# Two attention layers in split precision: products with values in one block, and another order of the first steps

**Profiler page.** The page is one execution under the profiler, slowest core; times in us unless marked ns, Lnnn a source line. Parts: engine busy times, 40 slices in busy tenths (PEclk is TensorE's granted clock), DMA queues, the critical chain, the costliest instruction groups (busy, mean ns, idle before and its releaser), DMA issues.

```text
span 1297.5 us, 17537 instructions
## 1 busy us (share of the span) xinstructions
PE 1193.2 (92%) x6248; PEld 944.9 (73%) x6248; DVE 751.0 (58%) x1820; ACT 434.6 (33%) x760; POOL 407.6 (31%) x255
## 2 busy tenths in 40 slices
PE   6899999999999999999999999999999999996404
PEld 5778888888887888777777888888888888875201
DVE  6333333333333333476886666666666667678999
ACT  4543333333323343423232323232313232246304
POOL 4532222130313131340472525252535353220002
PEclk9999999999999999999999999999999999998757
DMA  6320202020202020010220202011010200000001
GB/s 203 114 81 1 81 0 81 0 73 8 73 8 73 8 73 1 10 57 1 82 73 9 73 9 72 8 44 37 15 65 0 81 0 35 1 3 1 0 0 65
DMA packets 45236, 52.56 MB, mean 41 GB/s; under 512 B 7568, under 2 KB 24592, under 8 KB 45200
## 3 DMA queue, kind: packets, MB, share of 16 engines
q1 hardware_dynamic: 44240, 51.02, 11.8%
q0 software_dynamic: 384, 1.05, 0.3%
q10 hardware_dynamic: 576, 0.02, 0.0%
HBM read 49.99 MB, written 2.10 MB: 40 GB/s over the span
## 4 chain that ended last, share of the span: by engine, by line
PE 83%; DVE 12%; ACT 2%; issue 1%; POOL 1%; DMA 0%; DVEq 0%; SPq 0%; ACTq 0%
PE ring L381 23%; PE ring L383 22%; PE ring L382 22%; PE ring L539 4%; PE scores L460 4%; DVE rot L1409 2%; DVE rot L1405 2%; PE scores L506 2%; PE scores L470 2%; DVE rot L1407 2%; PE ring L511 1%; POOL wo_lo L966 1%; PE scores L397 1%; DMA rot<-in_ctx_t 0%; DVE ring L1450 0%
## 5 line engine op out<-in xcount | busy, mean ns | idle before, releaser
L381 PE MATMUL ring<-wo_hi,o_hi 128*128 128x512 f32 x512 | 207.1, 405 | 3.1 <-POOL wo_lo L966 3.0
L381 PE MATMUL ring<-z_hi,wq_hi 128*128 128x512 f32 x512 | 203.5, 398 | 2.8 <-POOL wq_lo L975 2.8
L382 PE MATMUL ring<-wo_lo,o_hi 128*128 128x512 f32 x512 | 200.4, 391 | 0.0
L383 PE MATMUL ring<-z_hi,wq_lo 128*128 128x512 f32 x512 | 200.2, 391 | 0.0
L382 PE MATMUL ring<-z_lo,wq_hi 128*128 128x512 f32 x512 | 199.9, 390 | 0.0
L383 PE MATMUL ring<-wo_hi,o_lo 128*128 128x512 f32 x512 | 199.9, 390 | 0.0
L1147 DVE TENSOR_TENSOR x<-ring,x 128x512 f32<-128x512 f32 x128 | 88.4, 691 | 162.2 <-PE ring L383 162.1
L1004 POOL TENSOR_TENSOR probs<-probs,row_inv_sb 128x512 f32<-128x512 f32 x64 | 65.5, 1044 | 332.9 <-DVE row_inv_sb L1177 332.9
L798 ACT ACTIVATE o_hi<-ring 128x512 fp32r<-128x512 f32 x128 | 71.1, 597 | 272.0 <-PE ring L539 272.0
L1186 DVE TENSOR_TENSOR probs_t_lo<-scores,probs_t_hi 128x512 fp32r<-128x512 f32 x64 | 41.2, 686 | 172.7 <-ACT probs_t_hi L777 172.1
L1192 DVE TENSOR_TENSOR o_lo<-ring,o_hi 128x512 fp32r<-128x512 f32 x128 | 83.8, 687 | 79.5 <-ACT o_hi L798 79.3
(11 more groups left out here) (257 smaller groups left out, 2124.8 us busy)
## 6 DMA issues: line engine op xcount, KB each, us to landing
wq_raw<-in_wq SPq DMA_DIRECT2D x16, 1024.0 KB, 7.1
wo_raw<-in_wo SPq DMA_DIRECT2D x16, 1024.0 KB, 5.3
wk_raw<-in_wkv SPq DMA_DIRECT2D x8, 256.0 KB, 5.9
wv_raw<-in_wkv SPq DMA_DIRECT2D x8, 256.0 KB, 2.7
wk_raw<-in_wk SPq DMA_DIRECT2D x8, 256.0 KB, 7.3
wv_raw<-in_wv SPq DMA_DIRECT2D x8, 256.0 KB, 2.8
out_x<-x SPq DMA_DIRECT2D x8, 256.0 KB, 2.2
rot<-in_ctx_t SPq DMA_DIRECT2D x4, 256.0 KB, 6.0
```

Of the source, the lines that this page charges most:

```text
L381: pe.matmul(dst, hi_a[c], hi_b[c], start=(c == 0), stop=False)
L382: pe.matmul(dst, hi_a[c], lo_b[c], start=False, stop=False)
L383: last = pe.matmul(dst, lo_a[c], hi_b[c], start=False, stop=stop and c == n - 1)
```

**Timings so far.**

| | before |
|---|---|
| median of 3 runs | 1301.23 us |
| profiled execution, its own time | 1299.3 us |
| its span in the profile | 1297.5 us |
| TensorE matmul busy | 1193.2 us (92%) |
| VectorE busy | 751.0 us (58%) |
| ScalarE busy | 434.6 us (33%) |
| GpSimd busy | 407.6 us (31%) |
| mean granted TensorE clock | 0.97 |

**Reference program.**

```python
def attention(z, ctx, Wq, Wk, Wv, Wo):      # per group g: 4 query heads, 1 key head, 1 value head
    q, k, v = z @ Wq, ctx @ Wk, ctx @ Wv    # layer 0 adds biases; layer 1 turns q and k by
                                            # q * cos[pos] + rotate_half(q) * sin[pos], and masks
    attn = softmax(q @ k.T / sqrt(128))     # 64 x 64 for each sequence and head
    return (attn @ v) @ Wo                  # layer 0 adds bo

x = x + attention0(layernorm(x), ctx)
x = x + mixture_ffn(layernorm(x))
x = x + attention1(layernorm(x), ctx)
x = stream_mix(layernorm(x))                # 50 Sinkhorn iterations on 4 x 4 blocks
```

**Change tried.** In all steps but a layer's first and last, the output projections of tiles 2 and 3 move from between the two halves of the products with values to ahead of both. In both first steps, values are turned and split right behind the scores' turn, and probabilities are turned ahead of the last projection. In layer 0's first step the next key's product goes behind the scores, the two table turns lie together, and VectorE, not ScalarE, copies the sines. The last two tiles of z for the second half of the tokens use ring banks 2 and 3 instead of the scores' banks, and the first scores no longer wait for them. bo has a buffer of its own (so the load of wo waits for nothing), the bias for the second half is added later, wq is split ahead of the first z, and in the last group wo is split ahead of the products with values.

```diff
@@ -47,7 +47,7 @@
...
 RING = 6
-FOUR_BANKS = {0: (0, 1), 7: (3, 4)}
+FOUR_BANKS = {0: (0, 1), 1: (2, 3), 7: (3, 4)}
 FFN0_SET = GROUPS
...
@@ -79,6 +79,7 @@
...
         probs = sb("probs", [P, 2, HB, S])
+        bo_row = sb("bo_row", [P, D])
...
@@ -131,7 +132,7 @@
...
         pos_order, pos_ready, tables_ready = sem("pos_order"), sem("pos_ready"), sem("tables_ready")
-        tables_out, mask_done = sem("tables_out"), sem("mask_done")
+        cos_out, sin_out, mask_done = sem("cos_out"), sem("sin_out"), sem("mask_done")
...
@@ -209,7 +210,7 @@
         probs_flat = probs[:].rearrange("p a b k -> p (a b k)")
-        bias_rows = (wo_raw[:, 0, :], probs_flat[:, 0:D])
+        bias_rows = (bo_row[:], probs_flat[:, 0:D])
         gate_wide_sb = probs_flat[:, D:].rearrange("p (t n) -> p t n", n=P)
...
@@ -233,6 +234,13 @@
         table_rows = rot[:].rearrange("p a n -> p (a n)").rearrange("p (t n) -> p t n", n=2 * P)
+        def in_tiles(table, i):
+            return table[:].rearrange("d (p t) -> d t p", t=TILES)[:, HT * i:HT * i + HT, :]
+        def of_tiles(ap):
+            return ap.rearrange("d (t p) -> d t p", p=P)
         late_ctx = [tab[:].rearrange("p (c n) -> p c n", c=2) for tab in (cos, sin)]
...
@@ -328,7 +336,6 @@
...
                              mask.rearrange("b q k -> q b k")).then_inc(mask_in, 16)
-            sp.wait_ge(bias_added, TILES)
             load_wo(0, 0)
...
@@ -392,12 +399,15 @@
...
                         pe.wait_ge(z_split, HT * m + t - 1)
+                    if m == 1 and t == 2:
+                        pe.wait_ge(att[0]["qk_read"], 1)
+                        pe.wait_ge(att[0]["vt_out"], 1)
                     dst = turn_bank(m, t)
...
-            def project_qk(a, h, dst_of, new_set=None, previous=None, prologue=False):
+            def project_qk(a, h, dst_of, new_set=None, previous=None, prologue=False, keys=True, before_last=None):
...
@@ -413,10 +423,14 @@
...
                         pe.wait_ge(a["o_split"], previous + i)
+                    if before_last is not None and not keys and i == GH - 1:
+                        before_last()
                     split_product(dst_of(1 + i), chunks(wq_hi, tok(i)), chunks(wq_lo, tok(i)),
                                   chunks(z_hi, half(h)), chunks(z_lo, half(h))).then_inc(a["qk_ready"], 1)
-                if prologue and layer_of(a):
-                    norm_turn(5, (0, 1))
+                if not keys:
+                    return
+                if before_last is not None:
+                    before_last()
                 if new_set is not None:
...
@@ -450,7 +464,7 @@
...
                     if first:
-                        pe.wait_ge(z_split, HT * (4 * layer_of(a) + 2))
+                        pe.wait_ge(z_split, HT * (4 * layer_of(a) + 2) - (2 if tables_too else 0))
                     else:
...
@@ -476,21 +490,42 @@
...
                     pe.wait_ge(wv_lo_done, n + 1)
+                def turn_probs():
+                    for hp in range(2):
+                        pe.wait_ge(a["probs_ready"], s * 2 + hp + 1)
+                        for b in range(PAIRS):
+                            mm = pe.transpose(scores[:, hp, tok(b)],
+                                              probs[:, hp, 2 * b:2 * b + 2, :].rearrange("p b k -> p (b k)"), ident[:])
+                        mm.then_inc(a["pt_ready"], 1)
+                def turn_values():
+                    pe.wait_ge(a["vt_out"], s + 1)
+                    for b in range(PAIRS):
+                        mm = pe.transpose(bank(h, 6)[:, tok(b)], v_t[:, tok(b)], ident[:])
+                    mm.then_inc(a["vtr_ready"], 1)
                 if first:
...
                 elif not layer_of(a):
-                    pe.wait_ge(tables_out, 4)
+                    pe.wait_ge(sin_out, 2)
                 if not tables_too:
...
                     make_scores()
-                    if not layer_of(a):
-                        pe.wait_ge(ctx_lo_done, KC + 2)
-                        pe.wait_ge(a["vt_out"], 1)
+                if tables_too:
+                    pe.wait_ge(ctx_lo_done, KC + 2)
+                    split_product(bank(0, 1 + GH), chunks(wk_hi), chunks(wk_lo),
+                                  chunks(ctx_hi, half(1)), chunks(ctx_lo, half(1))).then_inc(a["qk_ready"], 1)
                 turn_scores()
+                if first:
+                    turn_values()
+                if tables_too:
+                    pe.wait_ge(z_split, HT * 2)
                 if last:
...
@@ -498,18 +533,12 @@
...
                     project_qk(a, 1 - h, lambda j: bank(h, j), new_set=(n + 1 if h else None),
-                               previous=(None if first else s * 4 - 4))
-                for hp in range(2):
-                    pe.wait_ge(a["probs_ready"], s * 2 + hp + 1)
-                    for b in range(PAIRS):
-                        mm = pe.transpose(scores[:, hp, tok(b)],
-                                          probs[:, hp, 2 * b:2 * b + 2, :].rearrange("p b k -> p (b k)"), ident[:])
-                    mm.then_inc(a["pt_ready"], 1)
-                pe.wait_ge(a["vt_out"], s + 1)
-                for b in range(PAIRS):
-                    mm = pe.transpose(bank(h, 6)[:, tok(b)], v_t[:, tok(b)], ident[:])
-                mm.then_inc(a["vtr_ready"], 1)
+                               previous=(None if first else s * 4 - 4), keys=not tables_too,
+                               before_last=(turn_probs if first else None))
+                if not first:
+                    turn_probs()
+                if not first:
+                    turn_values()
                 if not first and not last:
...
@@ -518,12 +547,13 @@
...
                     project_out(a, lambda j: bank(h, j), (0, 1))
-                if last:
-                    project_out(a, lambda j: bank(h, j), (2,))
                 if not last:
                     pe.wait_ge(a["qk_read"], s * 5 + 10)
+                if not first:
+                    project_out(a, lambda j: bank(h, j), (2,) if last else (2, 3))
                 if tables_too:
                     turn_tables(0)
+                    turn_tables(1)
...
@@ -540,11 +570,10 @@
...
                                     mm.then_inc(a["pv_ready"], 1)
-                    if d == 0 and not first:
-                        project_out(a, lambda j: bank(h, j), (3,) if last else (2, 3))
+                    if d == 0 and last:
+                        project_out(a, lambda j: bank(h, j), (3,))
                     if d == 0 and tables_too:
-                        turn_tables(1)
-                        pe.wait_ge(tables_out, 2)
+                        pe.wait_ge(cos_out, 2)
...
@@ -581,7 +610,8 @@
...
                     pe.wait_ge(z_split, HT * (4 * layer + 1))
-                    project_qk(a, 0, lambda j: bank(1, j), new_set=L1_SET * layer, prologue=True)
+                    project_qk(a, 0, lambda j: bank(1, j), new_set=L1_SET * layer, prologue=True,
+                               before_last=lambda: norm_turn(5, (0, 1)))
                     norm_turn(5, (2, 3))
...
@@ -720,6 +750,13 @@
...
+            def queries_out(a, idx, parity, heads=range(GH)):
+                for i in heads:
+                    act.wait_ge(a["qk_ready"], idx + i + 1)
+                    act.activation(q_by_seq[:, :, i, :], by_seq(bank(parity, 1 + i)), ACT.Identity, bias=qk_bias[:, i:i + 1])\
+                        .then_inc(a["qk_read"], 1)
             def copy_qk(a, g, idx, parity):
...
@@ -731,13 +768,6 @@
...
                         act.activation(k[:], src, ACT.Identity, bias=qk_bias[:, GH:GH + 1]).then_inc(a["qk_read"], 1)
-            def tables_result(part):
-                act.wait_ge(tables_ready, part + 1)
-                for i in range(2):
-                    act.activation((cos, sin)[part][:].rearrange("d (p t) -> d t p", t=TILES)[:, HT * i:HT * i + HT, :],
-                                   table_bank[2 * part + i].rearrange("d (t p) -> d t p", p=P), ACT.Copy).then_inc(tables_out, 1)
...
@@ -754,33 +784,55 @@
...
                         .then_inc(a["scores_t_out"], 1)
+                def values_out():
+                    act.wait_ge(a["vt_ready"], s + 1)
+                    if layer_of(a):
+                        act.activation(v_t[:], bank(h, 0), ACT.Copy).then_inc(a["vt_out"], 1)
+                    else:
+                        act.wait_ge(v_bias_in, g * 16 + 16)
+                        act.activation(v_t[:], bank(h, 0), ACT.Identity, bias=v_bias[:, 1:2]).then_inc(a["vt_out"], 1)
+                def values_hi():
+                    act.wait_ge(a["vtr_ready"], s + 1)
+                    act.activation(v_hi[:], bank(h, 6).rearrange("p (b n) -> p b n", b=PAIRS), ACT.Copy).then_inc(a["v_hi_ready"], 1)
+                tables_too = first and not layer_of(a)
+                if tables_too:
+                    act.wait_ge(a["qk_ready"], 6)
```

(79 more changed lines are left out.)

**Effect.** Run time went down by 1.4%.

| | before | after |
|---|---|---|
| median | 1300.95 us (1298.99 to 1302.61, 4 runs) | 1283.30 us (1281.85 to 1284.28, 4 runs) |
| ratio after / before | | 0.9864, interval [0.9847, 0.9881] |
| span in the profile | 1297.5 us | 1280.0 us |
| TensorE matmul busy | 1193.2 us | 1180.1 us |
| ScalarE busy | 434.6 us | 428.9 us |

The account below looks back on a forecast made before the run. TensorE was taken to set the time in the steady steps of both attention layers. Savings of 11 + 3.5 + 1.5 = 16 us gave a forecast of 1285.5 us, range 1281 to 1292.

Parts of the forecast that it names:

- All three terms of that sum: Joined products with values 11 us, layer 0's first step 3.5, last steps 1.5: 16 us saved.
- TensorE bounds the steady steps: Steady steps, both attention layers: every piece of the chain of waits is TensorE's, so time off its stream shortens the end.
- The block: 28 steps, 14 a layer: joining the two halves of the products with values saves about 0.39 us each, 11 us.
- the block itself: 28 steps: two blocks of 0.90 us against one undivided of 1.70, so joining saves 0.10 to 0.18 us.
- the projections between: 28 steps: 24 projection matmuls between the halves take 5.71 us, unbroken 5.49 at 0.229 each; 0.22 us saved.
- The rival: 28 steps: ScalarE's o_hi copies and wo split delay next scores 0.7 us each, 20 us lost, 1305 us; chance of slower 0.04.
- Layer 0's first step: Waits of 1.75 us (z_lo) and 1.63 (ScalarE's scores copy) give 3 us, earlier wq split perhaps 0.5.
- Layer 1's first step: VectorE's chain there is only reordered, and values now wait for the keys' rotation: 0 us.
- The last steps: Waits of 1.5 us each for wo_lo; wo split earlier but probabilities then late: half of 3.0, 1.5 us saved.

**Why the prediction was right: the block, the first steps and the ends, point by point.**

**What made the kernel faster.** The main cause is the joined block of products with values. With this edit alone on the kernel before it took 1289.1 us against 1300.2, 11.1 of the 17.7 us, and the distance of two steady steps fell from 33.67 to 33.23 us in each of 28 steps. The kernel was forecast at 1285.5 us, in a range of 1281 to 1292, and measured at 1283.3. (1301.23 less the forecast 16 us is 1285.2; the difference of 0.3 bears on nothing.) All three terms of that sum came out larger than forecast: 12.2 us for 11, some 4.5 for 3.5 and 1.7 for 1.5.

**TensorE bounds the steady steps: right.** Each step of both layers' loops kept its distance to 0.01 us, and every piece of the chain in them is TensorE's.

**The block, forecast at 0.39 us a step: mechanism right, size a little small, 0.434.** The forecast had 0.10 to 0.18 for the block itself and 0.22 for the projections between; they came out at 1.80 - 1.62 = 0.18 and, as the rest of the 0.434, 0.25. The low end of the first came from the only undivided block that the trace before had, whose 1.70 us held a start after a wait; for the upper end the forecast gave no row, and its 0.39 takes 0.17 without saying why. The second was small since the forecast put unbroken projection matmuls at 0.229 us, and they ran at 0.227 (18 of them from 185.09 to 189.17).

Why a border costs is seen in the rows of weight loads. Here is the end of a projection in the changed kernel and the start of the products with values (start us, duration us, engine; PEld is the weight load):

```profile
189.17 0.39 PE L389 MATMUL ring<-wo_lo,o_hi 128*128 128x512 f32 x1
189.18 0.19 PEld L390 LDWEIGHTS ring<-wo_hi,o_lo 128*128 128x128 f32 x1
189.40 0.39 PE L390 MATMUL ring<-wo_hi,o_lo 128*128 128x512 f32 x1
189.72 0.19 PEld L569 LDWEIGHTS ring<-probs_t_hi,v_hi 64*128 64x128 f32 x2 [0.35 <-issue]
189.72 0.38 PE L569 MATMUL ring<-probs_t_hi,v_hi 64*128 64x256 f32 x2
...
189.94 0.28 PE L569 MATMUL ring<-probs_t_lo,v_hi 64*128 64x256 f32 x2
```

Within the projection the next weights are loaded at the start of the running matmul (189.18 beside 189.17), and matmuls start 0.23 us apart. The 64-row weights are not loaded until 189.72, 0.32 after the last 128-row matmul began, and the weight path stands idle for 0.35 us that no semaphore explains. The first pair of 64-row matmuls is then 0.22 ahead of the next, where later pairs are 0.12 apart. With the four transposes of the values, which use 128 rows, moved from ahead of the first projection to between the second and the third, the kernel ran in 1282.6 us, the same as without. At that border (timeline of that kernel):

```profile
185.78 0.39 PE L390 MATMUL ring<-wo_hi,o_lo 128*128 128x512 f32 x1
186.01 0.60 PE L506 MATMUL ring<-ident,v_t 128*128 128x128 f32 x4
186.36 0.48 PE L388 MATMUL ring<-wo_hi,o_hi 128*128 128x512 f32 x1
```

the transposes begin 0.23 us after the last matmul, as any next matmul would. With the products in three blocks, one more visit between projections in each steady step, the kernel took 1311.5 us, 12.9 more than with two, or 0.46 a step. The Trainium skill, page "TensorEngine Tiling (Array Packing)", section Key Properties, says that a change of tiling mode drains TensorE, while a change of tile does not. The trace agrees with that rule: the price stands at each passage between 64 and 128 rows, and pairs that use the two 64-row halves follow each other at 0.12. The first matmul behind the scores, whose weights are 128 rows by 64 columns, is slow by as much (0.43 us in the chain of every step), so it need not be the number of rows alone. That the shape of the weights is the reason is argued from these rows and the transposes; no run changed it with all else the same.

**The rival, that ScalarE's copies would then hold up the next scores: did not come.** It was put at 1305 us. TensorE's list of waits for ScalarE's copy of the scores holds 1.8 us in two places after, 3.1 in three before, all in first steps or right behind them, none in the 28 steady ones. The undivided block that was already in layer 1's first step was the right evidence. The margin is 2.2 us in a step without a wo split (ScalarE's copies of the scores end at 227.16, and TensorE turns them at 229.34) and 0.55 in one with it (the split runs for 1.93 from 192.17, the copies end at 195.56, and TensorE turns the scores at 196.11). So in the step that splits wo, of the two read here, the rival was close. A related wait did come where two projections were put back between the halves while the early split of wo stayed: ScalarE then had the split ahead of its o_hi copies, and TensorE waited 2.2 us for the sums into x, once in each layer.

**Layer 0's first step, forecast at 3.5 us: mis-sized, some 4.5 us.** The forecast took 3 us from two waits (1.75 for z_lo and 1.63 for ScalarE's copy of the next scores) and 0.5 from the earlier split of wq. The first two gave 2.25: the one of 1.75 is gone, but the one of 1.63 only fell to 1.13. Three pieces were too small or missing. Placing the next key's product behind the scores filled a wait of 0.78 us for ScalarE's copy, and turning values and probabilities early removed one of 1.30 us for v_lo, neither of them in my sum; against them stands a new wait of 0.78 for the copy of a query. TensorE's waits in this stretch were 1.75 + 0.78 + 1.30 + 0.43 + 1.63 = 5.89 us before and 0.78 + 0.43 + 1.13 = 2.34 after, 3.55 less. And splitting wq into ScalarE's idle time ahead of z is worth some 1.0 us and not 0.5: before, z_lo was done at 21.71, but the first query's product waited for GpSimd's wq_lo until 22.66.

Together that is 3.55 + 0.95 = 4.5 us. The executions show 4.3 to 6.7: four with the changed first step turned the second step's scores at 63.12, 63.85, 64.66 and 65.44 us, two with the old one at 69.78 and 69.76. What goes beyond 4.5 is not the change's. The execution at 65.44 ran the products ahead of z, and the first projections, as slowly as both old ones, and its gain is 4.3. The one at 63.12, the profile of the kernel after, was quicker in both places (last section): its first query's product began at 20.95 and not at 21.67 as in the other.

**Layer 1's first step, forecast at 0: right.** From the turn of the scores to the first product with values it was 659.21 - 640.21 = 19.00 us before and 644.65 - 625.84 = 18.81 after: VectorE does the same work in another order, and the wait changed its name (v_lo before, the keys' rotation after) and hardly its size (3.0 and 2.7). The 1.0 us that the profile loses there comes behind the wait, at a granted clock of 0.57 (644 to 648 us) against 1.00 before. The kernel with only the block changed, whose first step is the old one, lost more there.

**The last steps, forecast at 1.5 us: right in sum, 1.7, but by luck.** The forecast took half of the two waits of 1.5 us for wo_lo, since the probabilities would then come late. From the scores of the last step to its first product with values, layer 0 went from 17.01 to 15.36 us, the whole wait of 1.51 and a little more. Layer 1, where rotation and mask make the probabilities later, went from 17.01 to 16.93: the wait of 1.51 us for wo_lo was followed by waits of 0.89 and 0.34 for GpSimd's probabilities. So the step that was half wrong is that the probabilities come late in both layers: they did so only in layer 1, and there they took nearly all.

What stays open: the single parts of layer 0's first step (banks for z, the order of wq, the key's product) were not run one by one; their shares are read from waits. Nor was the wait that the early split of wo makes with two blocks taken out in a run of its own, nor the number of rows changed with all else the same.

**What to carry to other kernels.**

On a stream that TensorE bounds, gather the matmuls that contract over 64 rows into one block: here each visit of them between 128-row matmuls cost 0.43 to 0.46 us, though no wait for a semaphore was added in the steady steps, while an added visit of 128-row transposes cost nothing measurable. Look for it in the weight-load rows: a load that does not start beside the running matmul, with idle time before it that no engine ended. When a wait ends late by one cause, ask what stands next in line: the early split of wo won 1.65 us in one layer and 0.08 in the other, since the probabilities arrived only then.

**What the runs showed of the hardware that was not expected.**

The same instructions run at different clock levels in different executions. Here is the granted clock of the kernel before and of the kernel after at the same place of layer 0's first projections (stretches of 20 to 23 and 23 to 26.5 us; columns are the stretch, its length, busy us and count of TensorE's matmuls, its weight loads, VectorE, ScalarE and GpSimd, granted clock, DMA share, GB/s). Before:

```profile
20.00:23.00 3.00, 0.34 (x1) 0.36 (x2) 3.00 (x6) 3.00 (x7) 1.76 (x2) 0.96 1.34 184
23.00:26.50 3.50, 3.50 (x10) 2.69 (x10) 3.16 (x10) 2.33 (x5) 3.50 (x4) 0.55 0.24 35
```

After, the same two stretches:

```profile
20.00:23.00 3.00, 2.05 (x9) 1.71 (x10) 3.00 (x6) 0.99 (x2) 1.38 (x2) 1.00 1.33 188
23.00:26.50 3.50, 3.50 (x17) 2.91 (x16) 3.16 (x9) 1.69 (x3) 3.03 (x3) 1.00 1.08 235
```

Before, the clock stood at its lower level, 1.2 GHz, for most of 23 to 26.5 us after a wait of 2.80 us, and 10 matmuls ran; after, it stayed at 2.4 GHz after a wait of 2.50, and 17 ran. But the kernel with the turns between projections, whose first step is the changed one, fell to 0.57 in the same stretch after only 1.89 us:

```profile
23.00:26.50 3.50, 3.50 (x10) 2.72 (x10) 3.16 (x10) 1.76 (x3) 3.50 (x4) 0.57 1.03 292
```

So this drop is not the change's to remove. At the start it is the same: four products of ctx_lo with wk_hi, at 12.79 us in the kernel after and at 12.78 in the kernel with the turns between projections, took 1.17 us in the first and 1.91 in the second. The two kernels are alike there, and the kernel before took 1.91 us too. So of the 6.7 us by which the one profile was ahead some 2 are not the change's. It went the other way in layer 1's first step, where a VectorE chain leaves TensorE to wait. The products with values there took 1.70 us in the kernel before. In the chain of the kernel after:

```profile
644.65 2.93 PE ring L569 x14
647.58 2.02 PE scores L474 x16
```

In the chain of the kernel with only the block changed:

```profile
653.38 2.08 PE ring L539 x24
655.46 3.09 PE scores L460 x16
```

Products and scores together took 4.95 and 5.17 us, against 3.58 before. And in a product behind the last attention, after 5.0 us in which TensorE made eight transposes and waited, 12 matmuls took 3.07 us before (granted clock 1.00 from 1174 to 1178 us) and 4.54 after (0.66 from 1155 to 1160), which is the 1.5 us of the tail. The Trainium skill, page "TensorE: Matmul & The Clock Gate", Part 1, says that the number of slow matmuls at the start of one and the same kernel varies from run to run. These traces agree with the 1.17 and 1.91 us above, and show the same behind waits in the middle of a kernel. A ledger from one profile on each side is good to about 2 us here; the 28 equal steps are what it can settle to 0.01.
